# Layer 1's rows transposed unnormalised, with the RMS factor applied at the softmax

### Which function is being tuned?

```python
var = jnp.mean(jnp.square(hidden_states), axis=-1, keepdims=True)
normed = hidden_states * jax.lax.rsqrt(var + EPS) * norm_w
q = split_heads(normed @ wq)
k = split_heads(key_value_states @ wk)
v = split_heads(key_value_states @ wv)
scores = jnp.einsum('bhqd,bhkd->bhqk', q, k)
attn = jax.nn.softmax(scores.astype(jnp.float32), axis=-1).astype(scores.dtype)
ctx = jnp.einsum('bhqk,bhkd->bhqd', attn, v)
return hidden_states + ctx.transpose(0, 2, 1, 3).reshape(b, q_len, N_HEADS * D_KV) @ wo
```

### What was edited?

TensorE transposes `x1` itself, as soon as it is written, and the pass that writes `x1n` is gone. The queries and scores are then those of unnormalised rows, so the row's factor `rs1` is multiplied in later: it is the exponential's `scale` (one value per partition), and a new VectorE instruction of 128x4 multiplies each group's negated maximum by it. `rs1` is held in two buffers, because it is now read until the batch's last exponential; GpSimd waits for the exponentials of two batches before when it writes it. Layer 0's `o0` is no longer overwritten, so its next write waits for the transposes of `o0` alone.

```diff
-        ms1, ms1_eps, rs1 = sb("ms1", [P, TT]), sb("ms1_eps", [P, TT]), sb("rs1", [P, TT])
-        x1n = o0
+        ms1, ms1_eps = sb("ms1", [P, TT]), sb("ms1_eps", [P, TT])
+        rs1 = [sb(f"rs1_{u}", [P, TT]) for u in range(2)]
...
+        raw_max = sb("raw_max", [P, 4, HG])
...
-            def root1(c):
+            def root1(c, u):
                 wait(pool, ms1_done, 1, c, 1)
+                wait(pool, exp_done, NG, c - 2, NG)
                 pool.tensor_tensor(ms1_eps[:, :], ms1[:, :], eps1[:, :], ALU.add).then_inc(ms1_eps_done, 1)
                 wait(pool, ms1_eps_done, 1, c, 1)
-                pool.tensor_tensor(rs1[:, :], ms1_eps[:, :], half[:, 0:2], ALU.pow).then_inc(rs1_done, 1)
+                pool.tensor_tensor(rs1[u][:, :], ms1_eps[:, :], half[:, 0:2], ALU.pow).then_inc(rs1_done, 1)
...
-            def normed1(c, u):
-                wait(act, rs1_done, 1, c, 1)
-                wait(act, pe_oT, 1, c, 1)
-                for t in range(TT):
-                    last = act.activation(x1n[:, t, :], x1[u][:, t, :], ACT.Copy, scale=rs1[:, t:t + 1])
-                last.then_inc(x1n_done, 1)
...
-            def exponentials(b, g):
+            def exponentials(b, u, g):
 
                 wait(act, max_done, NG, b, g + 1)
                 wait(act, pe_pT, NG, b, g - 3)
                 for h in range(HG):
                     last = act.activation(probs[g % 4][:, h, :], score_ps[g % 2][:, h * CTX:(h + 1) * CTX], ACT.Exp,
-                                          bias=neg_max[:, g % 4, h:h + 1], accum_out=sums[:, g % 4, h:h + 1])
+                                          scale=rs1[u][:, g % 2:g % 2 + 1], bias=neg_max[:, g % 4, h:h + 1], accum_out=sums[:, g % 4, h:h + 1])
                 last.then_inc(exp_done, 1)
...
                     v_copy(s - 1, 1 - u, 0)
-                    normed1(s - 1, 1 - u)
...
                 if t == 0:
-                    wait(dve, pe_xT, 1, c, 0)
+                    wait(dve, pe_oT, 1, c, 0)
...
-            def maxima(b, g):
+            def maxima(b, u, g):
 
                 wait(dve, pe_s, NG, b, g + 1)
                 view = score_ps[g % 2][:, 0:GC].rearrange("p (h n) -> p h n", h=HG)
-                dve.tensor_reduce(neg_max[:, g % 4, :], view, X_AXIS, ALU.max, negate=True).then_inc(max_done, 1)
+                dve.tensor_reduce(raw_max[:, g % 4, :], view, X_AXIS, ALU.max, negate=True).then_inc(raw_max_done, 1)
+                wait(dve, raw_max_done, NG, b, g + 1)
+                wait(dve, rs1_done, 1, b, 1)
+                dve.tensor_scalar(neg_max[:, g % 4, :], raw_max[:, g % 4, :], rs1[u][:, g % 2:g % 2 + 1], None,
+                                  ALU.mult).then_inc(max_done, 1)
...
-            def x1_transposed(c, s, kind):
+            def x1_transposed(c, u, s, kind):
                 bank = take_bank("xT", s, kind)
-                wait(pe, x1n_done, 1, c, 1)
-                transposes(bank, x1n, pe_xT)
+                wait(pe, x1_done, 1, c, 1)
+                transposes(bank, x1[u], pe_xT)
```

More of the change, by code:

```diff
@@ L161, in build @@
         ms_done, q0_done, oT_hi_done = sem("ms_done"), sem("q0_done"), sem("oT_hi_done")
-        ms1_done, x1n_done, x1T_hi_done = sem("ms1_done"), sem("x1n_done"), sem("x1T_hi_done")
+        ms1_done, x1T_hi_done = sem("ms1_done"), sem("x1T_hi_done")
         k_hi_done, v_done, q_hi_done = sem("k_hi_done"), sem("v_done"), sem("q_hi_done")
@@ L169, in build @@
         x1_done, x1T_done, k_done, q_done = sem("x1_done"), sem("x1T_done"), sem("k_done"), sem("q_done")
-        max_done, rsum_done = sem("max_done"), sem("rsum_done")
+        raw_max_done, max_done, rsum_done = sem("raw_max_done"), sem("max_done"), sem("rsum_done")
         c_done, y_done = sem("c_done"), sem("y_done")
@@ L375, in slot @@
                 if live(1):
-                    root1(s - 1)
+                    root1(s - 1, 1 - u)
                 if live(2):
@@ L538, in slot @@
                 if live(2):
-                    exponentials(s - 2, 4)
+                    exponentials(s - 2, u, 4)
                 if live(1):
@@ L545, in slot @@
                     pT_copy(s - 2, 2)
-                    exponentials(s - 2, 5)
+                    exponentials(s - 2, u, 5)
                 if live(1):
@@ L558, in slot @@
                 if live(2):
-                    exponentials(s - 2, 6)
+                    exponentials(s - 2, u, 6)
                     pT_copy(s - 2, 4)
@@ L568, in slot @@
                     pT_copy(s - 2, 5)
-                    exponentials(s - 2, 7)
+                    exponentials(s - 2, u, 7)
                 if live(1):
@@ L575, in slot @@
                 if live(1):
-                    exponentials(s - 1, 0)
+                    exponentials(s - 1, 1 - u, 0)
                 if later(-1):
@@ L583, in slot @@
                     q_high(s - 1, 2)
-                    exponentials(s - 1, 1)
+                    exponentials(s - 1, 1 - u, 1)
                 if live(2):
@@ L588, in slot @@
                     pT_copy(s - 1, 0)
-                    exponentials(s - 1, 2)
+                    exponentials(s - 1, 1 - u, 2)
                     pT_copy(s - 1, 1)
@@ L593, in slot @@
                 if live(1):
-                    exponentials(s - 1, 3)
+                    exponentials(s - 1, 1 - u, 3)
                 if live(0):
@@ L785, in slot @@
                 if live(2):
-                    maxima(s - 2, 5)
+                    maxima(s - 2, u, 5)
                     q_low(s - 2, 3)
@@ L791, in slot @@
                 if live(2):
-                    maxima(s - 2, 6)
+                    maxima(s - 2, u, 6)
                     c_low(s - 2, 0)
@@ L797, in slot @@
                 if live(2):
-                    maxima(s - 2, 7)
+                    maxima(s - 2, u, 7)
                 if live(0):
@@ L813, in slot @@
                 if live(1):
-                    maxima(s - 1, 0)
+                    maxima(s - 1, 1 - u, 0)
                     q_low(s - 1, 1)
@@ L820, in slot @@
                 if live(1):
-                    maxima(s - 1, 1)
+                    maxima(s - 1, 1 - u, 1)
                 if live(0):
@@ L835, in slot @@
                 if live(1):
-                    maxima(s - 1, 2)
+                    maxima(s - 1, 1 - u, 2)
                 if live(0):
@@ L846, in slot @@
                 if live(1):
-                    maxima(s - 1, 3)
+                    maxima(s - 1, 1 - u, 3)
                 if live(0):
@@ L852, in slot @@
                 if live(1):
-                    maxima(s - 1, 4)
+                    maxima(s - 1, 1 - u, 4)
                 if live(0):
@@ L1067, in slot @@
                 if live(0):
-                    x1_transposed(s, s, kind)
+                    x1_transposed(s, u, s, kind)
                 if live(1):
```

### What does the profiler show before the change?

The page is one execution under the profiler, slowest core; times in us unless marked ns, Lnnn a source line. Parts: engine busy times, 40 slices in busy tenths (PEclk is TensorE's granted clock), DMA queues, the critical chain, the costliest instruction groups (busy, mean ns, idle before and its releaser), DMA issues.

```text
span 1211.4 us, 26800 instructions
## 1 busy us (share of the span) xinstructions
PE 1174.9 (97%) x9280; PEld 1054.2 (87%) x9280; DVE 828.6 (68%) x1618; ACT 913.4 (75%) x3309; POOL 500.9 (41%) x554
## 2 busy tenths in 40 slices
PE   1899999999999999999999999999999999999998
PEld 1788898998898999898999998999988899989886
DVE  4776677766677766677766677766676766776753
ACT  4587777787777787777877777877777877777775
POOL 2444443444443444443443443543533443534422
PEclk7999999999999999999999999999999999999999
DMA  8223311222312223311232212233202223212200
GB/s 283 90 87 95 96 53 60 79 96 96 95 48 67 78 96 96 94 46 62 86 96 96 90 40 69 90 96 96 89 29 75 95 96 95 74 40 79 70 9 18
DMA packets 56059, 98.24 MB, mean 81 GB/s; under 512 B 12652, under 2 KB 43116, under 8 KB 55928
## 3 DMA queue, kind: packets, MB, share of 16 engines
q0 software_dynamic: 9216, 50.34, 12.9%
q1 hardware_dynamic: 46168, 45.69, 11.8%
q10 hardware_dynamic: 544, 0.52, 0.1%
HBM read 80.25 MB, written 16.28 MB: 80 GB/s over the span
## 4 chain that ended last, share of the span: by engine, by line
PE 95%; DVE 2%; DMA 1%; issue 1%; ACT 1%; POOL 0%; POOLq 0%; ACTq 0%
PE turn_ps L878 27%; PE turn_ps L1018 15%; PE score_ps L878 14%; PE c_ps L1002 11%; PE pT_ps L989 9%; PE g_ps L944 9%; PE g_ps L878 7%; PE turn_ps L906 2%; DMA near<-kv_table,row_now 1%; DVE prod L626 0%; DMA kv_table<-kv 0%; ACT probs L485 0%; DVE s L632 0%; POOL near L336 0%; DVE w0kv_lo L745 0%
## 5 line engine op out<-in xcount | busy, mean ns | idle before, releaser
L350 POOL TENSOR_TENSOR probs<-probs,rsum 128x480 f32<-128x480 f32 x256 | 294.3, 1154 | 582.9 <-DVE rsum L721 581.0
L485 ACT ACTIVATE probs<-score_ps,neg_max 128x120 f32<-128x120 f32 x1024 | 355.7, 370 | 3.5 <-DVE neg_max L717 2.6
L495 ACT ACTIVATE pT_sb<-pT_ps 120x512 f32<-120x512 f32 x256 | 154.3, 603 | 103.6 <-PE pT_ps L989 103.6
L485 ACT ACTIVATION_READ_ACCUMULATOR probs<-score_ps,neg_max 128x1 f32 x1024 | 222.4, 217 | 0.0
L717 DVE TENSOR_REDUCE neg_max<-score_ps 128x4 f32<-128x480 f32 x256 | 164.6, 643 | 11.8 <-PE score_ps L878 10.8
L989 PE MATMUL pT_ps<-ident,probs 128*120 128x128 f32 x1024 | 155.3, 274 | 2.1 <-ACT pT_sb L495 1.1
L878 PE MATMUL turn_ps<-x1T_hi,w1q_hi 128*128 128x256 f32 x512 | 152.9, 299 | 0.1
L1018 PE MATMUL turn_ps<-w1o_hi,c_hi 128*128 128x256 f32 x512 | 149.2, 291 | 0.0
L878 PE MATMUL score_ps<-k_hi,q_hi 128*128 128x240 f32 x512 | 143.5, 280 | 1.7 <-ACT probs L485 1.0
L878 PE MATMUL turn_ps<-x1T_hi,w1q_lo 128*128 128x256 f32 x512 | 144.5, 282 | 0.0
L878 PE MATMUL turn_ps<-x1T_lo,w1q_hi 128*128 128x256 f32 x512 | 144.2, 282 | 0.0
(11 more groups left out here) (103 smaller groups left out, 2934.1 us busy)
## 6 DMA issues: line engine op xcount, KB each, us to landing
xT_in<-in_xT SPq DMA_DIRECT2D x32, 256.0 KB, 4.3
x_in<-in_x SPq DMA_DIRECT2D x32, 256.0 KB, 4.4
out<-y SPq DMA_DIRECT2D x32, 256.0 KB, 2.2
kv_table<-kv SPq DMA_DIRECT2D x32, 240.0 KB, 2.4
ctxT_in<-in_ctxT SPq DMA_DIRECT2D x32, 120.0 KB, 4.5
ctx_in<-in_ctx SPq DMA_DIRECT2D x32, 120.0 KB, 5.0
v_sb<-in_w1v SPq DMA_DIRECT2D x1, 1024.0 KB, 5.3
near<-in_w1q SPq DMA_DIRECT2D x1, 1024.0 KB, 8.2
```

The source lines that it names most:

```text
L350: pool.tensor_tensor(p, p, rsum[:, g % 4, :].unsqueeze(2).broadcast_to([P, HG, CTX]), ALU.mult).then_inc(norm_done, 1)
L485: last = act.activation(probs[g % 4][:, h, :], score_ps[g % 2][:, h * CTX:(h + 1) * CTX], ACT.Exp, bias=neg_max[:, g % 4, h:h + 1], accum_ ...
L495: act.activation(pT_sb[0:CTX, hg % 2, :, t * P:(t + 1) * P], pT_ps[0:CTX, :].rearrange("p (h n) -> p h n", h=HG), ACT.Copy).then_inc(pT_do ...
```

### How long did it take before?

| | before |
|---|---|
| median of 3 runs | 1213.41 us (1213.28 to 1214.75) |
| profiled execution, own time / span | 1213.25 us / 1211.4 us |
| TensorE (PE) busy | 1174.9 us (97%) |
| ScalarE (ACT) busy | 913.4 us (75%) |
| VectorE (DVE) busy | 828.6 us (68%) |
| GpSimd (POOL) busy | 500.9 us (41%) |
| chain of waits that ended last, TensorE's share | 95% |
| mean granted TensorE clock | 0.993 |

### What did the forecast say?

TensorE, busy 97% of the span, was taken to bound the kernel. Some 0.5 us each at start and end, less 0.5 us for the removed pass, made 1213.4 + 0.5 = 1213.9 us; forecast 1214.0 us, range 1212.4 to 1218.0.

### What happened to the run time?

The edit hardly moved the run time (+0.23%).

The change takes 1217.20 us (median of 13 runs, 1215.61 to 1219.33) against 1214.37 us before (13 runs, 1212.94 to 1215.70): a ratio of 1.0023, 95% interval 1.0015 to 1.0032. A second series gave 1.0030 (1.0020 to 1.0041). So it is about 3 us slower.

The account below looks back on a forecast made before the run.

Parts of the forecast that it names:

- TensorE bounds the kernel, and steady slots hide the added work: Whole span: TensorE busy 97%, its instructions unchanged; added work lies beside it, so no loss in a steady slot.
- The room at the tightest place: Last group's exponentials before TensorE writes their bank: 0.59 us of room, less 0.34 us, leaves 0.25 us.
- The price of the scale pointer: Each exponential: 84 ns more, from copies of 682 and 598 ns; 0.34 us for a group of four.
- The gain of 0.5 us from the removed pass of ScalarE over the rows: Near the end: TensorE's single wait on the normalised rows goes, giving back about 0.5 us at most.
- "Some 0.5 us" at the start: Start, where TensorE already waits for the exponentials' chain: the added work costs some 0.5 us.
- priced at 0.25 us by the nearest row: VectorE's new small instruction per group: 186 ns by its nearest row, about 0.25 us with the wait on its own result.
- "Some 0.5 us" at the end: End, where TensorE already waits for this chain: the added work costs some 0.5 us.
- two single waits of the kernel before: TensorE's waits on what the change touches: 1.0 us for an exponential near the start, 0.5 us for normalised rows near the end.
- The rival named beforehand: Costlier pointers or less room: TensorE waits about 0.15 us in each of 32 slots, about 1219 us; slower by over 0.2%: 0.24.

### Why was the prediction right in the steady slots and short at the start?

- **The main cause.** The change is 3 us slower because its added work stands on the chain that TensorE waits for in the first three slots and the last, while the pipeline fills and drains. The largest single piece in the traces is one multiplication of a maximum that stood 2.4 to 2.6 us in place of 0.23 us, behind GpSimd; it cost TensorE about 1.9 us. Leaving the multiplication out for the first two of 32 batches alone took the ratio to before from 1.0030 (1.0020 to 1.0041) to 1.0011 (1.0002 to 1.0020), 2.3 us; leaving it out for all took it to 1.0004 (0.9995 to 1.0013).
- **TensorE bounds the kernel, and steady slots hide the added work: right.** ScalarE became 66 us busier and VectorE 60 us, and between 75 and 1160 us TensorE lost nothing; it even came 1.0 us closer to the kernel before. The room at the tightest place, between the last exponentials of a batch and the scores that need their bank, was foreseen at 0.25 us and measured 0.21 us.
- **The price of the scale pointer (one scale per partition, read from SBUF): right.** 84 ns were taken from a copy with and one without a pointer; the exponential grew by 87 ns (370 to 457). The Trainium skill, "ScalarE: Activation LUTs", section "What ACT_TABLE_LOAD costs", gives about 93 ns for each pointer operand, added one to another; the trace agrees within 6 ns, on an instruction that already had a bias pointer.
- **The gain of 0.5 us from the removed pass of ScalarE over the rows: nearly right.** The wait near the end was 0.45 us, and TensorE gained 0.7 us there in every kernel without the pass.
- **"Some 0.5 us" at the start: this term was mis-sized, and it is the step that failed.** It stood for all that the longer exponentials and the new multiplication cost at the start, and the runs put 3.5 us in its place. By the starts of the same transposes on TensorE, the stretch from 46 to 75 us of the kernel before took 0.4 us longer with neither addition, 1.7 us with the pointer alone, 1.3 us with the multiplication alone and 3.8 us with both. The prediction priced one group of exponentials (0.34 us) and a multiplication that waits for no other engine. Instead the start pays more than once: the wait of 1.0 us on an exponential became 1.5 us in every kernel with the pointer, and later the multiplication met GpSimd.
- **The multiplication was priced at 0.25 us by the nearest row, as if VectorE ran alone.** In 253 of 256 cases it did: 0.23 us. In the third slot it stood 2.57 us and 2.41 us in two traces, and ended both times 0.04 us behind the last of three GpSimd instructions that ran back to back (74.26 and 74.22 us; 76.81 and 76.77 us). With the maximum read from PSUM in place of SBUF, at the same point of GpSimd's work, it took 0.22 us, and TensorE lost 0.5 us and not 2.4 us between 66 and 75 us. The Trainium skill, "SBUF — State Buffer", section "Who interferes with whom", says that of a VectorE instruction in a mode that uses both read ports and a GpSimd instruction the one that issues first keeps the shared ports for its whole instruction while the other is blocked, and counts `tensor_scalar` among those that can enter such a mode. The two traces and the PSUM run agree that it is shut out, for an instruction of four elements per row; that it stood through two further GpSimd instructions goes beyond that sentence, and 29 multiplications that started 0.13 to 0.16 us into a gather were not held (0.23 us each). The pointer and the multiplication need each other here: between 66 and 75 us the pointer alone cost 0.7 us and the multiplication alone nothing, since the multiplication then came before the gather.
- **"Some 0.5 us" at the end: half of what it was.** Both additions together cost 1.1 us in the last slot, the pointer alone 0.8 us and the multiplication alone 0.4 us. Three waits of TensorE hold the 1.1 us, and each grew by about what one group's four exponentials grew (0.35 us): on a copy of transposed probabilities from 0.32 to 0.69 us, on GpSimd's normalisation from 0.91 to 1.28 us, and on an exponential from nothing to 0.34 us. The prediction named two single waits of the kernel before; the waits on these copies (1.1 us together) and on the normalisation (0.9 us) stood in the same view and were left out.
- **The rival named beforehand, a wait of 0.15 us in every slot, did not occur**, though the time, 1217.20 us, came out between the forecast (1214.0 us) and the rival's (1219 us). The range reached up to 1218.0 us, and the only way up that the prediction priced was that rival, so that it holds the time is partly luck; a second series of the change had a median of 1218.01 us. A loss of over 0.2% had been given a chance of 0.24.
- **What stays open.** Every kernel without the pass gained 0.7 to 1.6 us over the 29 and a half steady slots, with the query products 3 ns shorter each (282 to 279 ns) and the output products 3 ns longer (278 to 281 ns); the pass alone was not put back, and no run tells why. Nor is it shown why the lower clock is more frequent with the change: its mean granted clock was 0.990 or less in 10 of 21 runs, against 6 of the 51 runs of the kernel before whose clock is on record. The clock alone is not the loss: among runs with a mean clock of 0.993 the change took 1215.75 us (median of 7) and the kernel before 1213.13 us (median of 23), 2.6 us less, and without the multiplication in the first two batches it was 1213.70 us (median of 6). In the first execution of the change a granted clock of 0.58 at 38 to 42 us, where before had 1.00, went with 1.0 us of the 4.2 us between the two traces, ahead of the added work. Single executions of one kernel differ by up to 4 us (1215.57 to 1219.73 us), more than the whole effect, so the effect is read from medians and from stretches, not from two spans.

### What carries over to other kernels?

In a pipelined kernel price an addition three times: in a steady slot by the room at its tightest place, and at the start and at the end by the whole chain, since there more than one group paid here. A wait in the profile of before that occurs once, in the first slots or the last, can mark such a chain. And price a small VectorE instruction on SBUF with the GpSimd instructions that it can land beside; reading it from PSUM, or not needing it (a softmax takes any bias), removed the meeting here.

### What did the runs show of the hardware?

A VectorE multiplication of 128x4 can stand for 2.41 and 2.57 us behind GpSimd instructions of about 1 us each: it waited for the rest of one and for all of two more that ran back to back, and the profile counts this as busy time, so only the single duration tells it. Two others, which started 0.50 us into a single GpSimd instruction of 0.99 us, stood for 0.51 us and ended 0.02 us behind it. With the maximum read from PSUM all 256 took 0.22 us. A GpSimd gather does not shut it out from its first moment: in a steady slot a multiplication that started at 620.23, 0.14 us into a gather (620.09), took 0.23 us, while those that started 0.65 and 0.82 us into one stood. The one that started 0.65 us in (71.69 us) would have ended, at 0.23 us, before GpSimd's next instruction started at 72.01 us, which points to the gather itself; from which moment on it holds the access was not tried.

```profile
620.23 0.23 DVE L714 TENSOR_SCALAR neg_max<-raw_max,rs 128x4 f32<-128x4 f32 x1
```

```profile
620.09 0.94 POOL L337 DMA_INDIRECT near<-kv_table,row_now  x1 [0.30 <-issue]
```
